# Feed-forward operands as two scaled fp16 halves, more of them transposed by DMA

## The edit

The wide matrix and the normalised tiles are held as two fp16 halves instead of two fp32r halves. To fit the range, A, the gates and three groups of W's row tiles, (0, 1), (2, 3, 4) and (5, 6, 7), get a power-of-two scale each: ScalarE and VectorE take each chunk's largest magnitude (`bound`), TensorE transposes the column of maxima, VectorE cuts it to its exponent, TensorE spreads it to all partitions (`flip_bounds`, `spread_bounds`), and VectorE makes the scales. The normalised tiles are lifted by 1024 in their coefficients. The scales are undone in B, in the gates' exponentials and in the last addition (`finish`). Row tiles 5, 6 and 7 of W are split where they lie and transposed by DMA, and so are the normalised tiles 1 to 7; tile 0 stays on TensorE. The pieces of the 1162 columns are now 394, 384 and 384 (last tile: 394, 512, 256; before 388, 388 and 386, and in the last tile 452, 452, 258). The context chunks lie in a ring of 11 slots with the weights, in place of landing areas of their own.

```diff
+    group_tiles = [(0, 1), (2, 3, 4), (5, 6, 7)]
+    by_dma = group_tiles[-1]
+    group_of = {o: p for p, tiles in enumerate(group_tiles) for o in tiles}
+    edges = [0, 256, 640, O]
+    LAST = 256
...
+    act_bounds = [("A", 0), ("W", 1), ("W", 2), ("W", 3), ("W", 4), ("W", 6), ("W", 7)]
+    dve_bounds = [("W", 0), ("gates", 0), ("W", 5)]
...
             def transpose_ln(t):
-                n = by_dma.index(t)
-                sp.wait_ge(ln_halved, n + 1)
-                if n:
-                    sp.wait_ge(ln_joined, n)
-                sp.dma_start(halvesT, halves, transpose=True).then_inc(ln_transposed[t], 16)
+                sp.wait_ge(nat_lo, t)
+                if t >= 2:
+                    sp.wait_ge(base_part, NP * (t - 1))
+                sp.dma_start(lnT[:, t % 2, :, :].rearrange("p h (k t) -> p (h k) t", k=KT),
+                             nat[:, t % 2, :, :].rearrange("p h d -> p (h d)"), transpose=True
+                             ).then_inc(ln_transposed[t], 16)
...
             for t in range(MT):
                 load_x(t)
-            for c in range(CPB):
-                load_own(("ctx", c))
-            for n in range(NS):
+            for n in range(CPB + 2):
                 load(n)
-            for o in range(OWN_W, O // P):
-                load_own(("W", o))
+            load_flat_gates()
+            for n in range(CPB + 2, CPB + 2 + O // P):
+                load(n)
             load_x(MT)
             load_x(MT + 1)
-            load(NS)
+            load(CPB + 2 + O // P)
             sp.dma_start(tb[:, :], b_base.rearrange("(a d) -> a d", a=1).to_broadcast([P, O])).then_inc(s_bias, 16)
             load_x(MT + 2)
             load_x(MT + 3)
-            for n in range(NS + 1, len(chunks)):
+            for n in range(CPB + 3 + O // P, len(chunks)):
                 load(n)
+            for n, o in enumerate(by_dma):
+                sp.wait_ge(wnat_lo, n + 1)
+                c0 = OFF + GP + o * P
+                sp.dma_start(WT[:, :, c0:c0 + P], wnat[:, n, :, :].rearrange("p h d -> p (h d)"), transpose=True
+                             ).then_inc(W_transposed, 16)
+            transpose_ln(1)
...
+            def bound(key):
+                n = act_bounds.index(key)
+                arrived(act, key)
+                if n >= 4:
+                    act.wait_ge(act_bounded, n - 3)
+                c = bound_column[key]
+                nc.scalar.activation(nat[:, n // 2 % 2, n % 2, :].bitcast(BF16), home(key), ACT.Abs,
+                                     accum_out=mx[:, c:c + 1]).then_inc(act_bounded, 1)
...
+                if key[0] in ("A", "gates", "W"):
+                    act.wait_ge(scale_ready, chain_of(key) + 1)
+                    g = scaled_by(key)
+                    nc.scalar.activation(hi, src, ACT.Copy, scale=scale_of[:, g:g + 1]).then_inc(flip_hi, 1)
+                else:
+                    nc.scalar.copy(hi, src).then_inc(flip_hi, 1)
...
                 act.wait_ge(coefs[1], t + 1)
-                nc.scalar.activation(w, xs[:, t, :], ACT.Identity, bias=cf[:, 1, t, 4:5],
+                nc.scalar.activation(work[:, t % NW, :], xs[:, t, :], ACT.Identity, bias=cf[:, 1, t, 4:5],
                                      scale=cf[:, 1, t, 3:4]).then_inc(ln_ready, 1)
...
+                if t:
+                    if t >= 3:
+                        act.wait_ge(ln_transposed[t - 2], 16)
+                    else:
+                        act.wait_ge(act_bounded, len(act_bounds))
+                    nc.scalar.activation(nat[:, t % 2, 0, :], xs[:, t, :], ACT.Identity, bias=cf[:, 1, t, 4:5],
+                                         scale=cf[:, 1, t, 3:4]).then_inc(nat_hi, 1)
+            def natural_W_hi(n):
+                act.wait_ge(scale_ready, NP)
+                nc.scalar.activation(wnat[:, n, 0, :], home(("W", by_dma[n])), ACT.Copy,
+                                     scale=scale_of[:, 1 + NP:2 + NP]).then_inc(wnat_hi, 1)
...
+            bound(("A", 0))
+            bound(("W", 1))
+            bound(("W", 2))
+            bound(("W", 3))
             scale_columns(0, 1)
-            for key in early:
+            for key in early[:4]:
+                split_hi(key)
+            bound(("W", 4))
+            for key in early[4:]:
                 split_hi(key)
             normalise(0)
-            for key in [("ln", 0, 0), ("ln", 0, 1)] + late[:7]:
+            bound(("W", 6))
+            for key in [("ln", 0, 0), ("ln", 0, 1)] + late[:3]:
                 split_hi(key)
-            normalise(1)
-            for key in late[7:10]:
+            bound(("W", 7))
+            for key in late[3:6]:
                 split_hi(key)
+            for n in range(len(by_dma)):
+                natural_W_hi(n)
...
+            def cut_bounds(p):
+                n = 3 if p == 0 else 1
+                dve.wait_ge(flipped, flip_no["bounds", p] + 1)
+                src = bank[flip_bank_of["bounds", p]][0:1, 0:n * P].rearrange("q (n c) -> q n c", n=n)
+                link(nc.vector.tensor_reduce(top[0:1, 0, 0:n], src, AX.X, ALU.max))
+                if p:
+                    dve.wait_ge(bounds_spread, p)
+                nc.vector.tensor_scalar(top[0:1, 1, 0:n].bitcast(U32), top[0:1, 0, 0:n].bitcast(U32),
+                                        EXPONENT_BITS, None, ALU.bitwise_and).then_inc(bounds_cut, 1)
+            def make_scales(p):
+                n = 3 if p == 0 else 1
+                dve.wait_ge(bounds_spread, p + 1)
+                src = bank[flip_bank_of["bounds", p]][:, 3 * P:3 * P + n]
+                nc.vector.tensor_scalar(inv_scale[:, scales_in(p)], src, 1.0 / OPERAND_TOP, LEAST_BOUND / OPERAND_TOP,
+                                        ALU.mult, ALU.max).then_inc(bounds_read, 1)
+                dve.wait_ge(bounds_read, p + 1)
+                nc.vector.reciprocal(scale_of[:, scales_in(p)], inv_scale[:, scales_in(p)]).then_inc(scale_ready, 1)
+            def natural_W_lo(n):
+                dve.wait_ge(wnat_hi, n + 1)
+                nc.vector.scalar_tensor_tensor(out=wnat[:, n, 1, :], in0=home(("W", by_dma[n])),
+                                               scalar=scale_of[:, 1 + NP:2 + NP], in1=wnat[:, n, 0, :],
+                                               op0=ALU.mult, op1=ALU.subtract).then_inc(wnat_lo, 1)
+            def natural_lo(t):
+                dve.wait_ge(ln_ready, t + 1)
+                dve.wait_ge(nat_hi, t)
+                nc.vector.tensor_tensor(nat[:, t % 2, 1, :], work[:, t % NW, :], nat[:, t % 2, 0, :],
+                                        ALU.subtract).then_inc(nat_lo, 1)
...
+                    for p, a, c, n in segments_of(t, i):
+                        part = xs[:, t, c:c + n]
+                        ins = nc.vector.scalar_tensor_tensor(out=part, in0=bank[3 * j + i][:, a:a + n],
+                                                             scalar=out_scale[:, p:p + 1], in1=part,
+                                                             op0=ALU.mult, op1=ALU.add)
+                    ins.then_inc(out_part, 1)
...
+            bound(("W", 0))
+            bound(("gates", 0))
             row_term(0)
             round_ctx(7)
-            link(nc.vector.tensor_scalar(NBT, BT_, -1.0, None, ALU.mult))
-            for m in range(MT):
-                add_product(0, 0, m)
+            add_product(0, 0, 0)
+            bound_group(0)
+            add_product(0, 0, 1)
+            cut_bounds(0)
+            add_product(0, 0, 2)
+            add_product(0, 0, 3)
             add_column(0, 0, 0)
+            make_scales(0)
             half_stats(1, 0, 0)
             add_column(0, 1, 0)
             add_product(0, 1, 0)
@@ -827,36 +995,44 @@
             split_lo(early[2])
             split_lo(early[3])
             add_product(0, 1, 1)
-            for key in early[4:]:
+            bound_group(1)
+            for key in early[4:6]:
                 split_lo(key)
+            cut_bounds(1)
+            split_lo(early[6])
             add_product(0, 1, 2)
+            make_scales(1)
+            bound(("W", 5))
             split_lo(("ln", 0, 0))
             split_lo(("ln", 0, 1))
             add_product(0, 1, 3)
-            for key in late[:3]:
+            split_lo(late[0])
+            bound_group(2)
+            for key in late[1:3]:
                 split_lo(key)
             ln_moments(1, 1)
-            for key in late[3:10]:
-                split_lo(key)
+            split_lo(late[3])
+            cut_bounds(2)
+            split_lo(late[4])
+            make_scales(2)
+            split_lo(late[5])
+            for n in range(len(by_dma)):
+                natural_W_lo(n)
...
+                    if b == 0 and k2 == 1:
+                        flip_bounds(0)
+                    if b == 0 and k2 == 2:
+                        spread_bounds(0)
...
+            def flip_bounds(p):
+                pb = flip_bank(("bounds", p))
+                pe.wait_ge(bounds_ready, p + 1)
```

(103 more changed lines are left out.)

236 lines of the change are left out of this document (131 added, 105 removed).

## The computation

```python
def fake_quant(x, scale, zp):
    q = jnp.clip(jnp.round(x / scale + zp), 0, 255)
    return (q - zp) * scale
def ffn(x):
    base = jnp.einsum('bsd,od->bso', x, W_base) + b_base
    gate = jax.nn.softmax(xf @ W_gate.T, axis=-1)
    thr = jax.nn.sigmoid(xf @ W_thr + b_thr[0]) * MAX_THRESHOLD
    adapted = gate - thr[:, None]
    w = adapted * (adapted >= 0)
    w = w / jnp.where(sum(w) == 0, 1, sum(w))
    h = jnp.einsum('nd,erd->ner', xf, A_w)
    moe = jnp.einsum('ner,ne,eor->no', h, w, B_w) * SCALING
    return base + moe
x = x + tanh(g_xattn) * (fake_quant(layernorm(x)) @ fake_quant(ctx))
x = x + tanh(g_ffn) * ffn(layernorm(x))
```

## Where the time went without the edit

| | before |
|---|---|
| median of three runs | 183.48 us |
| profiled execution's span | 181.5 us |
| TensorE matmul busy | 173.8 us (96%) |
| TensorE weight load busy | 151.0 us (83%) |
| VectorE busy | 115.4 us (64%) |
| ScalarE busy | 91.0 us (50%) |
| GpSimd busy | 71.7 us (40%) |
| chain that ended last | TensorE 89%, VectorE 4%, DMA 3%, ScalarE 2% |
| the three products of `combined` in that chain | 19% each |

### Profiler output for the unedited kernel

How to read it: one execution, slowest core, us unless ns; L and a number is a source line. 1 busy time by engine, 2 the same in 40 slices (tenths; PEclk the granted TensorE clock), 3 DMA queues, 4 the chain that set the end, 5 groups by cost and what they waited for, 6 DMA issues and landing times.

```text
span 181.5 us, 2896 instructions
## 1 busy us (share of the span) xinstructions
PE 173.8 (96%) x1058; PEld 151.0 (83%) x1058; DVE 115.4 (64%) x281; ACT 91.0 (50%) x123; POOL 71.7 (40%) x89
## 2 busy tenths in 40 slices
PE   4889999989999999999999999999999999999993
PEld 4774445769899999999954479999999999999993
DVE  0888969989887987978798564492451351351313
ACT  2389832584888945288610108042890890820300
POOL 3442004951001296185899998036500500500220
PEclk9999999999999999999999999999999999999999
DMA  5999999999340332065032000005309107102003
GB/s 219 308 394 386 389 404 412 344 353 394 111 121 0 97 134 116 4 117 162 14 88 88 0 0 0 4 0 110 121 0 177 58 0 183 50 4 116 2 0 116
DMA packets 19934, 25.39 MB, mean 140 GB/s; under 512 B 11207, under 2 KB 12615, under 8 KB 19920
## 3 DMA queue, kind: packets, MB, share of 16 engines
q1 hardware_dynamic: 19906, 25.21, 41.5%
q10 hardware_dynamic: 14, 0.00, 0.0%
HBM read 18.39 MB, written 4.19 MB: 124 GB/s over the span
## 4 chain that ended last, share of the span: by engine, by line
PE 89%; DVE 4%; DMA 3%; ACT 2%; ACTq 1%; issue 1%
PE bank L1055 19%; PE bank L1057 19%; PE bank L1056 19%; PE bank L931 14%; PE bank L1015 3%; DMA rt<-in_L_ffn_b_thr_dram 3%; PE bank L1043 2%; PE bank L1079 2%; PE bank L1081 2%; PE bank L1080 2%; PE bank L917 2%; PE bank L1086 1%; PE bank L991 1%; ACT WTh L512 1%; DVE q1T L655 1%; DVE q L689 1%
## 5 line engine op out<-in xcount | busy, mean ns | idle before, releaser
L1055 PE MATMUL bank<-WTh,lnTh 128*128 128x388 f32 (+3 forms) x192 | 67.2, 350 | 0.3 <-DVE lnTl L735 0.3
L1057 PE MATMUL bank<-WTh,lnTl 128*128 128x388 f32 (+3 forms) x192 | 65.1, 339 | 0.0
L1056 PE MATMUL bank<-WTl,lnTh 128*128 128x388 f32 (+3 forms) x192 | 65.0, 339 | 0.0
L1055 PEld LDWEIGHTS bank<-WTh,lnTh 128*128 128x128 f32 x192 | 36.1, 188 | 1.2 <-DVE lnTl L735 0.5
L1056 PEld LDWEIGHTS bank<-WTl,lnTh 128*128 128x128 f32 x192 | 36.2, 189 | 0.3
L1057 PEld LDWEIGHTS bank<-WTh,lnTl 128*128 128x128 f32 x192 | 36.2, 188 | 0.3
L440 POOL TENSOR_TENSOR xs<-xs,tb 128x1024 f32<-128x1024 f32 x8 | 19.3, 2408 | 39.5 <-ACT xs L494 39.5
L931 PE MATMUL bank<-q,q1T 128*128 128x512 bf16 x128 | 31.0, 389 | 0.0
L931 PEld LDWEIGHTS bank<-q,q1T 128*128 128x128 bf16 x128 | 12.6, 101 | 14.9 <-issue 1.7
L667 DVE BATCH_NORM_STATS2 st<-xs 128x6 f32<-128x512 f32 x32 | 20.9, 682 | 5.6 <-DMA xs<-in_x_dram 4.7
L434 POOL TENSOR_TENSOR xs<-xs,colbc 128x512 f32<-128x512 f32 x14 | 18.1, 1319 | 11.6 <-DVE xs L721 10.3
(11 more groups left out here) (102 smaller groups left out, 234.0 us busy)
## 6 DMA issues: line engine op xcount, KB each, us to landing
xs<-in_x_dram SPq DMA_DIRECT2D x8, 512.0 KB, 7.2
landing<-in_ctx_dram SPq DMA_DIRECT2D x8, 512.0 KB, 10.9
ring<-in_ctx_dram SPq DMA_DIRECT2D x8, 512.0 KB, 6.4
out_dram<-xs SPq DMA_DIRECT2D x7, 512.0 KB, 3.0
ring<-in_L_ffn_W_base_dram SPq DMA_DIRECT2D x4, 512.0 KB, 12.3
landing<-in_L_ffn_W_base_dram SPq DMA_DIRECT2D x4, 512.0 KB, 14.8
ring<-in_L_ffn_A_w_dram SPq DMA_DIRECT2D x1, 512.0 KB, 11.4
ring<-in_L_ffn_B_w_dram SPq DMA_DIRECT2D x1, 512.0 KB, 6.0
```

The lines of the kernel that those rows point to most:

```text
L1055: mm(o, hi, WTh[:, k, a:b], start=(k == 0), stop=False, skip_group_check=True)
L1056: mm(o, hi, WTl[:, k, a:b], start=False, stop=False, skip_group_check=True)
L1057: ins = mm(o, lo, WTh[:, k, a:b], start=False, stop=(k == KT - 1), skip_group_check=True)
```

## Timing with the edit

Slower: a run takes 5.9% more time than it did.

The changed kernel takes 194.19 us, the median of four runs (193.5 to 194.87), and the kernel before 183.28 us beside it: a ratio of 1.059, 95% interval 1.053 to 1.066. The change makes the kernel slower by 10.9 us; 174.5 us was forecast. The profiled execution is the shortest of the four (193.5 us, mean granted clock 0.981); two of the others had 0.963 to 0.965 and took 194.5 and 194.9 us.

The account below looks back on a forecast made before the run. TensorE was taken to bound the kernel almost everywhere. From 183.5 us, 16.8 removed and 0.6 + 3.5 + 3 added gave 173.8; small waits made it 174.5 us, range 168.5 to 181.0.

Parts of the forecast that it names:

- 16.8 us of TensorE work: Work removed from TensorE: shorter matmuls 8.8 us, last tile's piece 1.9, normalised tiles' transposes 3.5, W's transposes 2.6.
- 0.6 + 3.5 + 3 us for the new work: Added: scale instructions 0.6 us, bounds and scale wait before tile 0's product 3.5, third piece's wait for W 3.
- 2.6 were for W's transposes: On TensorE: three row tiles of W lose two groups of four transposes, about 0.44 us each, 2.6 us saved.
- 0.7 us for small waits: Whole kernel: small waits take the summed 173.8 us to the predicted 174.5 us.
- That TensorE bounds the kernel, so that what shortens its stream shortens the time,: Almost everywhere: TensorE busy 96% of the span, 89% of the chain; less work saves time if new producers keep up.
- The price of a matmul: Feed-forward matmuls of 387 columns: 0.18 us falls to 0.163 us, saving 1.1 us a tile, 8.8 in all.
- the extra 1.9 us for the last tile: Last tile's piece of about 256 columns: weight load sets the pace, falling from 0.189 to 0.101 us; 1.9 us saved.
- The start of tile 0's product: Before tile 0's product: four of seven ScalarE bounds fit idle time; the rest and the scale wait add 3.5 us.
- The eight small instructions: Instructions added for the scales, about 0.6 us.
- The wait for three W tiles: Tile 0's third piece: last W tile ready some 13 us after the product's start, TensorE work for 10: 3 us.
- its strongest way to a time that is not shorter: W transposes run serially behind context loads, tile 1's behind them; TensorE waits some 12 us more, 186 us; slower 0.08.
- A split and a transpose fit into a 13 us tile.: Tiles 2 to 7: a normalised tile's split and DMA transpose fit within one 13 us tile.

## Afterwards

### Why the prediction was wrong

**The measured outcome.** The kernel got 10.9 us slower (194.19 us against 183.28, ratio 1.059), where 174.5 us was forecast. It got slower because the fp16 operands need two new chains of work in front of and inside tile 0's product: the finding of the scales, and the split and DMA transpose of three row tiles of W. With constants in place of the scales, all of W transposed on TensorE and its last groups split before tile 1 is normalised, the kernel takes 181.37 us, 0.995 of the time before: the two chains together cost 11.8 us. It could not get much faster either, because the time that the fp16 products free on TensorE hardly reaches the end: what is left without the two chains is a gain of 0.9 us.

Finding the scales is the larger: taking it away alone saves 4.9 us (ratio 1.033), taking it away where W is on TensorE saves 8.3 (1.041 to 0.995). The DMA path of three W tiles costs 3.5 us where the scales are found (1.059 to 1.041) and 6.8 us where they are constants (1.033 to 0.995; 2.7 of these hang on where ScalarE splits W's last groups). They do not add up one by one. The profiles show a part of the reason. With constants alone the wait for the W tiles stayed (6.1 us, 5.8 before), and half clock lasted 5 us behind it instead of 3.5. With W on TensorE alone the wait of 2.7 us for the third scale was followed by some 3.5 us at half clock, which the changed kernel's profile does not have.

**What failed.** The forecast took 16.8 us of TensorE work away and added 0.6 + 3.5 + 3 us for the new work. It missed by 19.7 us. With both chains undone 14.2 of the 16.8 should be left (2.6 were for W's transposes, which are then back on TensorE); 0.9 was measured. This is some 13 us of the miss, and the larger part. The chains were priced at 7.1 us less the 2.6, 4.5 net; they cost 11.8. This is some 7 us of it (the forecast also had 0.7 us for small waits).

**That TensorE bounds the kernel, so that what shortens its stream shortens the time,** was right of the kernel before, with 96% busy and hardly a wait. It did not hold of the kernel with a shorter stream: the condition "as long as the new producers keep up" was priced, but they did not keep up, and neither did the producers that were there before, which the forecast did not price.

**The price of a matmul** was nearly right. 384 columns in fp16 start 0.163 us apart, as forecast from the bf16 product, and tiles 5 and 6 take 0.94 us less each, against a forecast of 1.1. Wrong was the extra 1.9 us for the last tile, from the premise that the weight load of 0.189 us sets the pace of the 258 columns: these fp32r matmuls already started 0.12 us apart before the change. From the kernel before:

```profile
174.17 0.28 PE L1055 MATMUL bank<-WTh,lnTh 128*128 128x258 f32 x1
174.30 0.28 PE L1056 MATMUL bank<-WTl,lnTh 128*128 128x258 f32 x1
```

The 256 fp16 columns take 0.109 us, a gain of 0.3 us over 24 matmuls. A weight load fell from 189 to 99 ns, and this bought nothing that shows: the distance of the starts goes with the columns before the change (0.177 us for 388, 0.12 for 258) and after it (0.163 for 384, 0.109 for 256). The Trainium skill ("TensorE: Matmul & The Clock Gate", section on weight-path perf modes) has the fast weight load on when the number of weights is 128 and the input is not FP32, and measures it at about twice the speed; the trace agrees with the factor, 189 to 99 ns.

**The start of tile 0's product, forecast 3.5 us later for the bounds and the wait for the scales.** It came 2.5 us later (43.34 us against 40.81). But the forecast stopped there. The third group's scale is needed inside the product, and TensorE's list has its spread between the matmuls: it waited 2.7 us there, with VectorE's two operations of 0.41 us queued behind 3 us of splits and moments. The eight small instructions were counted as TensorE time, 0.6 us, and not as a round trip through three engines' lists.

**The wait for three W tiles, forecast 3 us.** This is the most undersized of the terms added. The transposes were taken to end 13 us after the product's start; the last landed after 21.5 us. About half of the 8.5 us is that the splits ended late: 12.7 us after the product's start, where 13 less one latency of 4.3 leaves 8.7; with constants for scales they ended 9.8 us after it. The rest is the queue: the three transposes are issued one behind the other at 2.3 to 3.7 us each, so the last landed 8.8 us after the last split, not 4.3. TensorE was idle for 8.1 us (2.3 for the gates' weights behind the same splits on VectorE, 5.8 for the DMA) and then ran 3.5 us at a granted clock of 0.50, 1.2 GHz, which cost 1.75 us. The forecast named this queue as its strongest way to a time that is not shorter, with the transposes held behind the context loads and 12 us more of waiting. They did run one after another, but the first was issued 0.5 us after its input was ready, so the context loads were not what held it, and the path as a whole is worth 3.5 us of the 10.9. A slower kernel had been given a chance of 0.08. The Trainium skill ("DMA: Bandwidth & Descriptors", section on latency and other measured facts) gives a DMA transpose with a non-contiguous middle dimension 261 GB/s effective, measured on one kernel; here the stretch with the transposes moved 227 GB/s, some of it the last context loads, with the DMA engines busy throughout.

**"A split and a transpose fit into a 13 us tile."** The normalised tiles' transposes never made TensorE wait, so this holds of them. What was missed is that a shorter TensorE list does not make the other lists shorter. From tile 1 to the end the terms of the forecast come to 12.2 us (seven tiles at 1.1, three transposes of normalised tiles at 0.87, 1.9 for the last piece), and 1.1 us was saved. TensorE waited for the gate weights in tiles 1 to 4 by 1.87, 1.67, 1.34 and 1.08 us. Moving the gates' transpose back in TensorE's list in these tiles, with constants for scales and W on TensorE, shows what stands behind these waits. Up to the second batch's product the pace is not TensorE's: tile 1 took 13.45 us instead of 15.4, and the 1.9 us gained came back as a wait for the second batch's transposed operand, which grew from 0.8 to 2.7 us. In tile 3 it was a matter of order: it took 13.3 us instead of 14.8, in the profiled execution lost again to half clock behind the longer wait. The kernel took 181.31 us against 181.37, and 180.1 to 180.6 in the two executions whose mean clock was 1.00. Moving two items behind the gates on VectorE, in the changed kernel, tells the same: in tile 1 VectorE then waited 2.0 us for GpSimd instead, tile 3 fell from 14.9 to 13.3 us in the profile, and the median did not change by an amount that can be told (1.057 against 1.059). Which item would have to shrink in tiles 1 and 2 was not found, and no kernel was run with the normalised tiles back on TensorE, so how much of the loss there is theirs stays open.

### What to carry to other kernels

A kernel whose TensorE is 96% busy can have its other engines one or two microseconds behind; before counting matmul time as saved, compare stage by stage the length and the order of each other engine's list with TensorE's new one. A value that makes a round trip through several in-order lists costs the work queued ahead of it at each stop, not the length of its own instructions. Price several DMA transposes in a row by the time from issue to issue plus one latency, and look at what TensorE does at half clock after waiting for them.

### What the runs showed of the hardware

A 16-bit transpose of 128 x 2048 by DMA took 4.2 to 5.8 us from issue to landing in the changed kernel, and its issue held the queue for 1.8 to 3.7 us. Waits of 5.8 us (for the W tiles) and of 2.7 us (for the late splits with both chains undone) were each followed by matmuls at half clock (384 columns 0.32 us apart instead of 0.163). The wait of 2.72 us for the third scale was not followed by half clock in the profiled execution of the changed kernel, yet it was, by some 3.5 us of it, in the profiled executions of the same kernel with W on TensorE; and in that kernel a wait of 2.72 us at 64.83 us was not. So the length of the wait alone does not tell. An fp32r matmul ran 8% longer per column than an fp16 one (0.456 against 0.424 ns at 384 to 394 columns), and the 189 ns that its weight load shows in the profile overlap with the matmuls: 258 columns started every 0.12 us.
